# A three-layer graph network, a mixer and a mixture of experts on one core: six fixed units of edges per window, with dense steps between them

### Which function is being tuned?

```python
xn = layernorm(x)
h = xn                                     # three graph layers
for l in (0, 1, 2):
    seg = edge_type * 6250 + dst
    agg = segment_sum(h[src], seg, 8 * 6250).reshape(8, 6250, 256)
    h = einsum('rnd,rde->ne', agg, W[l]) + h @ root[l] + bias[l]
    h = relu(h) if l < 2 else sigmoid(h)
x = x + h + mixer(xn)                      # linear attention over all nodes (softmax over nodes for k), then a GELU block
t = layernorm(x)
x = x + moe(t)                             # 8 experts, two chosen per node, all 8 evaluated
```

### What was edited?

Tiles per chunk go from 2 to 4 and the ring from 13 to 7 chunks (28 tiles); a unit is now one chunk. Edges are padded to whole bodies of 7 x 4 tiles: 58 bodies, 406 chunks, 1,624 tiles per layer, where there were 62 bodies, 806 chunks and 1,612 tiles. Each window has 6 units written out, with waits on constants, and a short loop of variable length for the others, with one-hot matrices of their own (two halves of 2 tiles). The dense steps, which stood as one block between two windows, are put between the six units, for all engines. The sums go to two PSUM banks in turn, and VectorE, not a matmul with the identity, adds the root term (`h_sum`). To make room, the products use two banks in place of three in layers 1 to 3 (five in phase 0), and several SBUF tiles share memory. VectorE, not TensorE, now waits for the gathered chunk.

```diff
-TILES = 2
-RING = 13
-UNIT = 2
+TILES = 4
+RING = 7
+STATIC = 6
+HALF = 2
...
-    UNITS = CHUNKS // UNIT
+    UNITS = CHUNKS
...
-        ps_out = ps("ps_out", [128, 512])
+        ps_out = [ps(f"ps_out{i}", [128, 512]) for i in range(2)]
-        ps_y = [ps(f"ps_y{i}", [128, 512]) for i in range(3)]
+        ps_y = [ps(f"ps_y{i}", [128, 512]) for i in range(2)]
...
-        BANK = (0, 1, 2, 0, 1)
+        BANK = [(ps_y[0], ps_y[1], ps_b, ps_c, ps_a)] + [(ps_y[0], ps_y[1], ps_y[0], ps_y[1], ps_y[1])] * 2
...
 # TensorE: products(phase, win, blocks), in the order 1, 0, 4, 2, 3
-                    if b == 0 and not first:
+                    if b == 1 and not first:
                         pe.wait_ge(y_evac_act, T * 3)
-                    if b == 3:
+                        pe.wait_ge(y_evac_dve, T * 2)
+                    if phase and b == 2:
                         pe.wait_ge(y_evac_act, T * 3 + 1)
-                    if b == 1 and not first:
-                        pe.wait_ge(y_evac_dve, T * 2)
-                    if b == 4:
+                    if phase and b == 4:
                         pe.wait_ge(y_evac_dve, T * 2 + 1)
+                    if phase and b == 3:
+                        pe.wait_ge(y_evac_dve, T * 2 + 2)
...
 # VectorE
+            def unit(l, w, i):
+                if i == STATIC - 1:
+                    more_units(l, w)
+                k = (l * NW + w) * STATIC + i
...
+                dve.wait_ge(chunks_ready, pos + landed)
+                col = dve.snap((pos % UNITS) * TILES)
+                if k >= 2:
+                    dve.wait_ge(onehot_used, k - 1)
+                if i == 0:
+                    dve.wait_ge(nodes_set, l * NW + w + 1)
+                onehots(onehot[i % 2][:, :, :], WIN, nodes_now[w % 2][:, :], col, TILES).then_inc(onehot_ready, 1)
+            def summing(l, w):
...
+                nc.vector.tensor_tensor(h_sum[:, :], ps_out[w % 2][0:WIN, 0:D],
+                                        base_in[w % 2][:, :], ALU.add).then_inc(summed, 1)
...
 # TensorE
-                unit(first, True, False)
-                with pe.If(last > first):
-                    with pe.Fori(first + 1, last + 1) as pos:
-                        unit(pos, False, True)
-                pe.wait_ge(base_loaded[parity], turn * 16 + (16 + l * 16 * (NW // 2)))
-                nc.tensor.matmul(ps_out[0:WIN, 0:D], ident[0:WIN, 0:WIN], base_in[parity][:, :],
-                                 start=False, stop=True).then_inc(out_done, 1)
...
+            def unit(l, w, i):
+                last = i == STATIC - 1
+                if last:
+                    more_units(l, w)
+                    pe.reg_mov(start, read_int(pe, LAST + w, LAST_TOP))
...
+                pe.wait_ge(onehot_ready, k + 1)
+                for j in range(TILES):
+                    mm = add_tile(w, onehot[i % 2][:, j, :], slot, j, i == 0 and j == 0, last and j == TILES - 1)
+                    if i and j == 0:
+                        mm.then_inc(slots_free, 1)
+                mm.then_inc(onehot_used, 1)
...
+            def phase3(cur, prev, unit):
+                w = cur[0]
+                for i in range(STATIC):
+                    unit(i)
+                    if w >= 2:
+                        experts(window(w - 2), i)
                 if prev:
                     tokens_transposed(prev)
...
 # VectorE
+            def phase3(cur, prev, step):
+                w = cur[0]
+                before = window(w - 2) if w >= 2 else None
+                if before:
+                    largest_logit(before)
+                step(2)
+                if prev:
+                    assert layer_out(prev) == P3_CHAIN
+                if before:
+                    router(before)
+                step(3)
+                if before:
+                    take(before, range(0, 2))
+                step(4)
...
```

More of the change, by code:

```diff
@@ L309, in gps_program, with window @@
         LAST_TOP = (UNITS - 1) * NW
+        MORE_TOP = 3 * NW * UNITS + 1
+        def window(w):
+            return (w, w % 2, w // 2)
         def windows(eng, body, tail):
@@ L316, in windows @@
             for w in range(NW):
-                cur = (w, w % 2, w // 2)
+                cur = window(w)
                 body(cur, last)
@@ L704, in phase3_tail @@
             def phase3_tail(win):
+                warm(ACT.Exp)
+                squash(win)
+                experts(window(NW - 2))
                 copy_hT(3, win)
@@ L790, in _ @@
+            for at, values, whole in ((LAST, last_units, all_last), (MORE, more_of, all_more)):
+                once(nc.vector.tensor_scalar(values, values, regular, None, ALU.mult))
+                nc.vector.scalar_tensor_tensor(out=bounds[0:1, at:at + NW], in0=whole, scalar=general,
+                                               in1=values, op0=ALU.mult, op1=ALU.add)
+            nc.vector.tensor_copy(bounds[0:1, PASSES:PASSES + 1], repeats).then_inc(bounds_done, 1)
             dve.wait_ge(gnn_bias_loaded, 16 * 3)
@@ L837, in first_onehots @@
[L837 to L843, removed]
-                                        ALU.add).then_inc(nodes_set, 1)
-                dve.wait_ge(nodes_set, w + (l * NW + 1))
-                apart(dve)
-                onehot_unit(l, w, first)
@@ L850, in _ @@
-            steps = dve.snap(read_int(dve, NW - 1, LAST_TOP) + NW)
-            def phase_windows(l, before, body, tail):
-                first = dve.alloc_register(f"first_dve{l}")
-                last = dve.alloc_register(f"last_dve{l}")
-                dve.reg_mov(first, 0)
-                dve.reg_mov(last, read_int(dve, 0, LAST_TOP))
-                first_onehots(l, 0, 0)
-                def bound(reg):
-                    return dve.snap(reg, min_val=0, max_val=LAST_TOP)
-                def whole(cur, prev):
-                    w = cur[0]
-                    before(cur, prev)
-                    with dve.Fori(bound(first) + 1, bound(last) + 1) as pos:
-                        onehot_unit(l, w, pos)
-                    def ahead():
-                        if isinstance(w, int) and w == NW - 1:
-                            return
-                        following = read_int(dve, w + 1, LAST_TOP)
-                        dve.reg_mov(first, last)
-                        dve.reg_mov(last, following)
-                        first_onehots(l, w + 1, bound(first))
-                    body(cur, prev, ahead)
-                windows(dve, whole, tail)
@@ L880, in phase1, with whole_number, onehots @@
-            def phase1(cur, prev):
+            start = dve.alloc_register("start_dve")
+            done = dve.alloc_register("done_dve")
+            dve.reg_mov(done, 1)
+            passes = dve.snap(read_int(dve, PASSES, NW))
+            def whole_number(reg, top):
+                return dve.snap(reg, min_val=0, max_val=top)
+            def onehots(out, n, nodes, col, count):
+                return nc.vector.tensor_tensor(
+                    out, targets[:, bass.ds(col, count)].unsqueeze(2).broadcast_to([128, count, n]),
+                    nodes.unsqueeze(1).broadcast_to([128, count, n]), ALU.is_equal)
@@ new lines, in more_units @@
+            def more_units(l, w):
+                first = dve.snap(whole_number(start, LAST_TOP) + (STATIC - 1))
+                with dve.Fori(first, dve.snap(first + read_int(dve, MORE + w, UNITS))) as pos:
+                    n = whole_number(done, MORE_TOP)
+                    dve.wait_ge(chunks_ready, pos + landed)
+                    col = dve.snap((pos % UNITS) * TILES)
+                    for h in range(2):
+                        dve.wait_ge(more_used[h], n)
+                        apart(dve)
+                        onehots(onehot_more[h][:, :, :], WIN, nodes_now[w % 2][:, :],
+                                dve.snap(col + h * HALF), HALF).then_inc(more_ready[h], 1)
+                    dve.reg_mov(done, dve.snap(n + 1))
@@ new lines, in summing, with layer @@
+            def summing(l, w):
+                dve.wait_ge(base_loaded[w % 2], 16 * (l * (NW // 2) + w // 2 + 1))
+                dve.wait_ge(onehot_used, (l * NW + w + 1) * STATIC)
+                if 1 <= l * NW + w <= 2 * NW:
+                    dve.wait_ge(tr_done, NW + l * NW + w)
+                nc.vector.tensor_tensor(h_sum[:, :], ps_out[w % 2][0:WIN, 0:D],
+                                        base_in[w % 2][:, :], ALU.add).then_inc(summed, 1)
+            def layer(l, body, tail):
+                nonlocal landed
+                landed = dve.snap(passes * (l * CHUNKS) + 1)
+                dve.reg_mov(start, 0)
+                set_nodes(l, 0)
+                for w in range(NW):
+                    prev = window(w - 1) if w else None
+                    unit(l, w, 0)
+                    unit(l, w, 1)
+                    if prev:
+                        summing(l, w - 1)
+                    set_nodes(l, w + 1)
+                    body(window(w), prev, lambda i: unit(l, w, i))
```

(188 more changed lines are left out.)

305 lines of the change are left out of this document (151 added, 154 removed).

### What does the profiler show before the change?

How to read it: one execution, slowest core, us unless ns; L and a number is a source line. 1 busy time by engine, 2 the same in 40 slices (tenths; PEclk the granted TensorE clock), 3 DMA queues, 4 the chain that set the end, 5 groups by cost and what they waited for, 6 DMA issues and landing times.

```text
span 6867.7 us, 95192 instructions
## 1 busy us (share of the span) xinstructions
PE 5825.6 (85%) x23187; PEld 3962.2 (58%) x23187; DVE 2253.4 (33%) x6474; ACT 1103.5 (16%) x2854; POOL 4713.8 (69%) x4958
## 2 busy tenths in 40 slices
PE   4887888888888887898888889887888888898888
PEld 2333555555555554666666666665677766677667
DVE  2322222222222222333333333332344444444444
ACT  0111111111111111111111111111122222222222
POOL 0112777777777776777777777776777777777775
PEclk9988888888888888999999999998899999999999
DMA  4444444444444444444544445445333333333333
GB/s 115 133 130 140 143 140 137 137 139 142 138 137 137 138 143 122 143 145 143 150 144 145 144 145 148 144 145 150 111 112 113 112 114 113 113 113 113 114 113 87
DMA packets 357144, 900.35 MB, mean 131 GB/s; under 512 B 95972, under 2 KB 182732, under 8 KB 338090
## 3 DMA queue, kind: packets, MB, share of 16 engines
q0 software_dynamic: 232128, 634.17, 31.8%
q10 hardware_dynamic: 116050, 257.82, 12.7%
q1 hardware_dynamic: 8662, 4.78, 0.3%
HBM read 704.42 MB, written 192.01 MB: 131 GB/s over the span
## 4 chain that ended last, share of the span: by engine, by line
POOL 40%; issue 29%; PE 22%; DMA 6%; POOLq 1%; DVE 1%; ACT 1%; ACTq 0%; DVEq 0%; SPq 0%
POOL ring L428 40%; PE ps_out L1151 10%; DMA ring<-table,gather_idx 5%; PE ps_y L1112 5%; PE ps_y L1325 2%; PE ps_b L1336 1%; PE ps_c L1336 1%; PE ps_out L1164 1%; DMA x_in<-in_x_dram 1%; POOLq L423 1%; PE ps_b L1201 0%; PE ps_tr L1090 0%; POOLq L293 0%; DVE acc L1031 0%; PE ps_c L1211 0%
## 5 line engine op out<-in xcount | busy, mean ns | idle before, releaser
L428 POOL DMA_INDIRECT ring<-table,gather_idx x4836 | 4655.6, 963 | 1554.7 <-issue 1475.4
L1151 PE MATMUL ps_out<-ring,onehot 128*125 x10848 | 2994.8, 422 | 675.0 <-SPq L367 624.0
L1151 PEld LDWEIGHTS ps_out<-ring,onehot 128*125 128x125 f32 x10848 | 2015.3, 201 | 1629.0 <-issue 1357.8
L831 DVE TENSOR_TENSOR onehot<-targets,nodes_now 128x250 f32<-128x250 f32 x2712 | 1136.9, 421 | 2490.5 <-PE ps_out L1151 2440.1
L1112 PE MATMUL ps_y<-W,hT 128*125 128x512 f32 (+1 forms) x3000 | 1336.0, 593 | 40.5 <-DVE y_stage L721 39.4
L1112 PEld LDWEIGHTS ps_y<-W,hT 128*125 128x125 f32 x3000 | 586.0, 203 | 629.9 <-issue 534.0
L408 POOL TENSOR_TENSOR rstd<-mv,neg_half 125x1 f32<-125x1 f32 x100 | 55.0, 550 | 554.4 <-DVE mv L804 479.1
L444 ACT COPY y_stage<-ps_y 125x512 f32<-125x512 f32 x450 | 263.9, 586 | 1022.5 <-PE ps_y L1112 1022.5
L1325 PEld LDWEIGHTS ps_y<-hT,big 128*128 128x128 f32 x3200 | 411.9, 196 | 13.5
L1325 PE MATMUL ps_y<-hT,big 128*128 128x125 f32 x3200 | 419.3, 280 | 0.0
L695 ACT ACTIVATE gT<-ps_y,b1e 128x125 f32<-128x125 f32 x800 | 239.0, 363 | 265.1 <-PE ps_y L1325 264.2
(11 more groups left out here) (170 smaller groups left out, 2883.5 us busy)
## 6 DMA issues: line engine op xcount, KB each, us to landing
table<-y_stage ACTq DMA_DIRECT2D x150, 1008.0 KB
ring<-table,gather_idx POOLq DMA_INDIRECT x4836, 2.8
base_in<-table ACTq DMA_DIRECT2D x150, 125.0 KB
table<-y_stage ACTq DMA_DIRECT2D x150, 117.0 KB
x_in<-in_x_dram ACTq DMA_DIRECT2D x100, 125.0 KB
xn_in<-xn_scratch ACTq DMA_DIRECT2D x100, 125.0 KB
xn_scratch<-xn_in ACTq DMA_DIRECT2D x50, 125.0 KB
res_scratch<-res_win ACTq DMA_DIRECT2D x50, 125.0 KB
```

Of the source, the lines that this page charges most:

```text
L428: nc.gpsimd.indirect_dma_start(ring[:, c * D:(c + 1) * D], None, table[l], bass.IndirectOffsetOnAxis(ap=gather_idx[:, tile:tile + 1].bitca ...
L831: nc.vector.tensor_tensor(onehot[u][:, :, :], targets[:, bass.ds(col + u * TILES, TILES)].unsqueeze(2).broadcast_to([128, TILES, WIN]), no ...
L1151: mm = nc.tensor.matmul(ps_out[0:WIN, 0:D], onehot[u][:, j, :], ring[:, bass.ds(slot + j * D, D)], start=(start and u == 0 and j == 0), st ...
```

### How fast was the old version?

| | |
|---|---|
| median of 3 executions | 6856.05 us (6855.7 to 6866.72) |
| the profiled execution's own time | 6869.39 us |
| its span in the profile | 6867.7 us |
| mean granted TensorE clock | 0.904 |
| TensorE (PE) busy | 5825.6 us, 85% |
| GpSimd (POOL) busy | 4713.8 us, 69% |
| VectorE (DVE) busy | 2253.4 us, 33% |
| ScalarE (ACT) busy | 1103.5 us, 16% |
| chain that ended last | POOL 40%, issue 29%, PE 22%, DMA 6% |

### What did the forecast say?

The prediction took GpSimd's nearly back-to-back gathers to bound all three layers. Its terms, 46 + 10 + 8 - 8 = +56 us, gave 6,912 us, between 6,880 and 6,990 us; slower 0.75.

### Did it help?

The kernel now needs 1.2% more time.

The changed kernel takes 6,946.11 us (6,943.94 to 6,948.09, 6 runs) against 6,863.32 us (6,855.7 to 6,875.58, 6 runs): 83 us more, a ratio of 1.0119 with a 95% interval of 1.0106 to 1.0132. The prediction was 6,912 us, a loss of 56 us.

What follows compares the result with a forecast made beforehand.

Steps and rivals of the forecast that it cites:

- What bounds the kernel: In all three layers, GpSimd's nearly back-to-back gathers set the time, 1.269 us each; TensorE's idle time is waiting for them.
- 36 gathers at 1.269 us, 46 us: In the three layers, 12 padding tiles a layer add 36 gathers to the path that sets the time: +46 us.
- Phase 0, +10 us: First product waits for the previous window's last ScalarE copy, 0.57 us in about every second window: up to 14, say +10.
- The ends of the layers, +8 us: A four-tile chunk, its one-hot matrices and products in two banks lengthen each drain by some 2 to 3 us: +8.
- Stretched gathers: Strongest opposite case: gathers' excess over 949 + 300 ns comes from dense-work bursts and goes away, about 6,805 us; faster 0.13.
- The 8 us wait at the start of layer 2: GpSimd's longest wait for TensorE in layer 2, 8.0 us, is removed by the change: -8 us.
- Layer 3 as a risk: VectorE's layernorm and router chain precedes the one-hot matrices, so TensorE may fall behind the ring; time higher, no size given.

### Why was the prediction right in direction and too low in size?

The prediction said slower by 56 us, from +46 for gathers, +10 for phase 0, +8 for the ends of layers and -8 for a wait; the kernel became 83 us slower. In the profiles these terms came to +45, -27, +41 and -8 us, and another 28 us came from gathers that became longer, which the sum had at nothing: 79 us, where the spans of the two profiles differ by 78 us. Phase 0 was 37 us too dear in the prediction and the ends of the layers 33 us too cheap; that these two nearly cancelled is luck.

**The main cause: padding, some 63 of the 83 us.** With chunks of 4 tiles and a ring of 7 chunks the edges are padded to 1,624 tiles a layer, not 1,612. GpSimd's gathers set the time of all three layers, so 36 more of them cost 45 us; and as all padding edges point at one row of the table, the last chunks of each layer land late, the last one-hot 8.9 us after the last gather where distinct rows give 3.05 us. With the ring of the old kernel set to 28 tiles, and so only this padding added to it, it took 6,924.67 us against 6,861.44 us, 63 us more. With the padding gathers left out of the changed kernel it took 6,892.53 us, 53.6 us less.

**What bounds the kernel: right.** The step was that gathers follow each other almost without a break, and that TensorE's idle time is already waiting for them. The change took 323 us of busy time off TensorE and the time did not fall. After it no gather waits more than 0.3 us for TensorE.

**36 gathers at 1.269 us, 46 us: right for the issue.** It is 45.0 us at 0.946 + 0.305 us. That the padding rows would also land late was not seen; with the padding spread over different rows, and as many gathers, the changed kernel took 16 us less (6,930.02 us).

**Phase 0, +10 us: wrong in sign.** The step priced one later wait, the first product behind the last copy of the window before, and left out that the five product blocks also get five PSUM banks. Phase 0 became 26.8 us shorter in the changed kernel's profile, and 19 to 23 us in those of its four variants. The kernel before with five banks in phase 0 alone took 6,836.59 us against 6,860.28 us, and its first gather came at 611.0 us, not 637.1. There the longest wait of TensorE is 2.9 us, not 3.6, and the granted clock 0.95, not 0.90. In the kernel before, the 20 matmul records of a window that followed an idle stretch of 3.4 us took 9.21 us, those of the next window 7.89 us. Whether the shorter waits keep the clock up or the clock shortens the waits was not separated.

**The ends of the layers, +8 us: the mis-sized term.** The prediction charged 2 to 3 us an end for the larger chunk, from no row of the profile. The two pauses grew by 8.6 and 17.4 us and the tail by 14.7 us, 41 us in sum. Of that, 5 to 8 us each time are the late landing of padding: with the padding spread over different rows the time fell by 16 us, 5.4 us an end, and in the profile the pauses fell by 8.4 and 8.2 us and the tail by 6.9 us. The first pause is then 26.5 us, where the kernel before had 26.3 us, so no longer drain by the larger chunk itself shows there. In the pause between layers 2 and 3 another 7 us are the new order of the last window, where the up-projection and its transposes stand ahead of the products that the next table waits for: with the old order back, that pause fell from 42.3 to 35.2 us, though the time of 6,947.81 us could not show it. In the tail, the timeline has the rest of one more window's experts behind the last sum: from the end of the last sum to the next window's logits 5.4 us pass, where before they follow at once. This last part was only read, not tried.

**Stretched gathers: missing from the prediction.** The time of the gathers above 946 ns grew from 80.7 to 108.2 us. The prediction had this excess in view, but put it down to bursts of dense work and saw it only as something that could go away. A gather that starts during a one-hot comparison on VectorE is held up about until that instruction ends, and the new one-hots are longer: 679 ns, not 421. VectorE spends less time on one-hots in sum (975 us, not 1,137), but the gathers that have one beside them 0.1 us after their start are now 95.1 us over the usual in sum, not 61.5. Cutting them into halves of 128x250 gave 6,918.35 us, 27.8 us less, and an excess of 72.4 us. On this the Trainium skill, in "SBUF — State Buffer", section "Who interferes with whom", says that a VectorE instruction with two inputs in SBUF contends with a GpSimd instruction that reads SBUF, and that whichever comes first holds the port for the whole instruction. The trace agrees where the comparison comes first: a gather that starts 0.05 to 0.1 us into it is 221 ns longer beside one of 421 ns and 479 ns longer beside one of 679 ns, and not longer beside an addition with one input in PSUM. Where the gather comes first, the trace differs: a comparison that starts 0.1 to 0.9 us into a gather takes at most 681 ns, no longer than usual, so the gather is not seen to hold it up.

**The 8 us wait at the start of layer 2: right.** It was 7.97 us and is gone.

**Layer 3 as a risk: did not happen.** Between 4850 and 6800 us TensorE waits 252 us for one-hots, at most 3.4 us at a time; how much of it is VectorE's chain and how much the landing of chunks was not separated. The gathers do not wait for it: in layer 3, too, they wait at most 0.3 us for TensorE.

The pieces add up: +63 for padding alone, +28 for the longer one-hots, +7 for the order at the end of layer 2, about +8 for the rest of the tail (14.7 us less the late landing), -24 for five banks: 82 us, beside 83 us measured. They were measured one at a time and on profiles that differ by some us in stretches that nothing touched, so the sum is a check to within about 10 us; with the 53.6 us that the padding costs in the changed kernel, in place of 63, it is 73 us.

### What carries over to other kernels?

Where one engine issues transfers back to back, count its instructions first: a larger chunk or ring that pads the work to whole bodies adds issue time directly, however much it frees the other engines, and padding that points at one address lands late just where the pipeline drains. A longer instruction on an engine that is idle most of the time can still lengthen steps of the one that bounds the kernel, even when its time in sum falls; look at the excess over the median, and at what stands beside the long ones. When dense steps are moved between units, read the order of the last window by itself: there the next stage's input should come first.

### What was not expected of the hardware?

- Gathers of 128 rows that all read row 0 were issued as fast as others (0.95 + 0.30 us, 5.0 us for four), but VectorE, which waits for their landing, started on the last two chunks of four 6.6 us apart; with distinct rows the last one-hot started 3.05 us after the last gather, with one row 8.9 us.
- Gathers issued by GpSimd became up to about half a microsecond longer beside a VectorE comparison of 679 ns, and up to a quarter beside one of 421 ns; a comparison that started 0.1 to 0.9 us into a gather was not longer.
- Giving five product blocks five PSUM banks, not three, moved the granted clock between 100 and 600 us from 0.90 to 0.95, and the end of the phase from 637 to 611 us, with TensorE's busy share almost unchanged (84.5% and 84.8%).
